# New order tables and PSUM banks for all engines of a layer-norm, attention and gated-FFN kernel

## The diff under test

Every table of HEAD, PERIOD and TAIL is replaced: the same units with the same operations and waits stand in another order on each engine, some of them a step earlier or later, and TensorE's units take other banks. No function is changed. Units moved between steps show as another number of batches ahead (statistics of x `la 3 0` to `la 2 0` in PERIOD, `dn 0 1` to `dn 1 1`).

```diff
 HEAD = dict(
     sp=table("""
-        rw 0 0, xr 0 0, ld 1 0, xd 0 0, xd 0 1, lt 1 0, ld 2 0, lm 1 0, fl 0 0, lc 1 0, ls 0 0, ls 0 1, lm 2 0, ld 3 0, lc 2 0,
-        ls 0 2, ls 0 3, xd 1 0, xd 1 1, lt 2 0, mt 0 0, ld 4 0, lm 3 0, lc 3 0, ls 1 0, ls 1 1, mt 0 1, pv 0 0, zr 0 0, pv 0 1,
-        od 0 0, or 0 0, ob 0 0, ls 1 2, ls 1 3, pv 0 2, mt 1 0, zr 0 1, xd 2 0, xd 2 1, pv 0 3, od 0 1, or 0 1, ob 0 1, ls 2 0,
-        ls 2 1, pv 1 0, mt 1 1, op 0 0, op 0 1"""),
+        xd 0 0, xd 0 1, ld 1 0, lt 1 0, ld 2 0, ls 0 0, lm 1 0, ls 0 1, lc 1 0, rw 0 0, ls 0 2, xd 1 0, ls 0 3, xd 1 1, lm 2 0,
+        xr 0 0, fl 0 0, mt 0 0, ls 1 0, ls 1 1, lt 2 0, lc 2 0, mt 0 1, pv 0 0, pv 0 1, od 0 0, ls 1 2, or 0 0, ls 1 3, zr 0 0,
+        ob 0 0, xd 2 0, pv 0 2, ld 3 0, zr 0 1, xd 2 1, pv 0 3, mt 1 0, od 0 1, or 0 1, ob 0 1, mt 1 1, lt 3 0, ls 2 0, ls 2 1,
+        op 0 0, op 0 1"""),
...
     pe=table("""
-        tr 0 0 7, tr 0 1 6, qa 0 0 01, qa 0 1 23, gm 0 0 7, gm 0 1 6, v 0 0 7, qk 0 0, v 0 1 7, ga 0 0 45, ga 0 1 01, gg 0 0,
-        gg 0 1, ga 0 2 67, gg 0 2, ga 0 3 01, gg 0 3, sm 0 0 45, mk 0 0, sm 0 1 67, mk 0 1, qk 0 1, sm 0 2 45, mk 0 2, if 0 0,
-        sm 0 3 67, mk 0 3, sm 0 4 45, mk 0 4, sm 0 5 23, mk 0 5, ga 0 4 67, ga 0 5 45, sm 0 6 23, mk 0 6, gg 0 4, sm 0 7 01,
...
+        tr 0 0 2, tr 0 1 0, gm 0 0 5, v 0 0 3, v 0 1 0, qa 0 0 12, ga 0 0 45, qk 0 0, gg 0 0, ga 0 1 67, gg 0 1, ga 0 2 12, gg 0 2,
+        qa 0 1 34, qk 0 1, ga 0 3 12, gg 0 3, sm 0 0 56, gm 0 1 7, mk 0 0, sm 0 1 34, mk 0 1, ga 0 4 01, gg 0 4, ga 0 5 56,
+        sm 0 2 34, mk 0 2, gg 0 5, dn 0 0 7, sm 0 3 45, mk 0 3, sm 0 4 01, sm 0 5 23, mk 0 4, mk 0 5, v 1 0 6, sm 0 6 01, mk 0 6,
+        sm 0 7 23, mk 0 7, sm 0 8 45, mk 0 8, sm 0 9 01, mk 0 9, dn 0 1 6, sm 0 10 45, mk 0 10, sm 0 11 01, mk 0 11, sm 0 12 23,
+        v 1 1 7, mk 0 12, mt 0 0 01, qa 1 0 45, sm 0 13 01, mk 0 13, sm 0 14 67, mk 0 14, qk 1 0, sm 0 15 12, mk 0 15, st 0 0 67,
+        st 0 1 23, sm 0 16 01, mk 0 16, st 0 2 67, sm 0 17 45, mk 0 17, st 0 3 23, ga 1 0 01, sm 0 18 67, mk 0 18, st 0 4 45,
+        sm 0 19 23, mk 0 19, gg 1 0, st 0 5 67, sm 0 20 45, mk 0 20, sm 0 21 23, mk 0 21, pv 0 0 7, mt 0 1 45, sm 1 0 23, mk 1 0,
+        st 0 6 01, sm 1 1 45, mk 1 1, sm 1 2 67, if 0 0, mk 1 2, st 0 7 23, ga 1 1 01, sm 1 3 45, mk 1 3, sm 1 4 23, st 0 8 67,
+        mk 1 4, gg 1 1, sm 1 5 45, mk 1 5, st 0 9 23, ga 1 2 67, gg 1 2, sm 1 6 23, st 0 10 45, pv 0 1 0, mk 1 6, st 0 11 67,
+        qa 1 1 45, sm 1 7 23, mk 1 7, sm 1 8 67, st 0 12 01, mk 1 8, qk 1 1, st 0 13 01, sm 1 9 23, mk 1 9, ga 1 3 67, gg 1 3,
...

 PERIOD = dict(
     sp=table("""
-        zr 0 0, lt 2 0, ld 4 0, xr 0 0, lm 3 0, pv 0 1, lc 3 0, od 0 0, or 0 0, ob 0 0, ls 1 2, ls 1 3, mt 1 0, pv 0 2, zr 0 1,
-        xd 2 0, xd 2 1, pv 0 3, od 0 1, or 0 1, ob 0 1, ls 2 0, ls 2 1, pv 1 0, mt 1 1, op 0 0, op 0 1"""),
+        pv 0 0, zr 0 0, ld 3 0, xr 0 0, lm 2 0, lc 2 0, pv 0 1, od 0 0, ls 1 2, or 0 0, ls 1 3, ob 0 0, mt 1 0, xd 2 0, zr 0 1,
+        pv 0 2, lt 3 0, xd 2 1, pv 0 3, od 0 1, or 0 1, ob 0 1, ls 2 0, ls 2 1, mt 1 1, op 0 0, op 0 1"""),
     pool=table("""
-        st 0 5, hs 0 5, st 0 6, st 0 7, la 3 0, st 0 8, st 0 9, lb 2 0, hs 1 0, hs 1 1, st 0 10, st 0 11, st 0 12, st 0 13,
-        st 0 14, on 0 0, st 0 15, hs 1 2, st 0 16, st 0 17, st 0 18, st 0 19, hs 1 3, hs 1 4, st 1 0, st 1 1, st 1 2, st 1 3,
-        st 1 4, on 0 1, op 0 0, op 0 1"""),
+        st 0 7, st 0 8, st 0 9, la 2 0, st 0 10, st 0 11, hs 1 1, st 0 12, st 0 13, hs 1 2, lb 2 0, st 0 14, st 0 15, st 0 16,
+        st 0 17, st 0 18, on 0 0, st 0 19, hs 1 3, hs 1 4, hs 1 5, st 1 0, st 1 1, st 1 2, st 1 3, st 1 4, st 1 5, st 1 6, on 0 1,
+        hs 2 0, op 0 0, op 0 1"""),
     act=table("""
-        st 0 8, st 0 9, gg 1 1, v 1 1, hs 1 0, hs 1 1, dn 0 1, pv 0 1, st 0 10, st 0 11, st 0 12, qk 1 1, st 0 13, st 0 14, gg 1 2,
-        st 0 15, mt 1 0, gg 1 3, hs 1 2, os 0 0, pv 0 2, st 0 16, st 0 17, st 0 18, gg 1 4, st 0 19, gg 1 5, lx 2 0, hs 1 3,
-        hs 1 4, st 1 0, hs 1 5, dn 1 0, pv 0 3, st 1 1, v 2 0, st 1 2, st 1 3, st 1 4, st 1 5, qk 2 0, st 1 6, gg 2 0, os 0 1,
-        pv 1 0, mt 1 1, st 1 7"""),
+        st 0 8, st 0 9, v 1 0, v 1 1, st 0 10, gg 1 1, st 0 11, gg 1 2, hs 1 1, pv 0 1, st 0 12, st 0 13, hs 1 2, st 0 14, qk 1 1,
+        st 0 15, gg 1 3, st 0 16, gg 1 4, gg 1 5, mt 1 0, lx 2 0, pv 0 2, st 0 17, st 0 18, st 0 19, dn 1 0, hs 1 3, os 0 0,
+        hs 1 4, hs 1 5, st 1 0, pv 0 3, st 1 1, st 1 2, st 1 3, st 1 4, st 1 5, st 1 6, qk 2 0, gg 2 0, pv 1 0, st 1 7, os 0 1,
+        dn 1 1, hs 2 0, mt 1 1"""),
...
     pe=table("""
-        st 0 9 23, ga 1 1 45, gg 1 1, sm 1 0 01, sm 1 1 23, mk 1 0, mk 1 1, sm 1 2 67, mk 1 2, v 1 1 4, dn 0 1 5, sm 1 3 01,
-        sm 1 4 23, sm 1 5 67, mk 1 3, mk 1 4, mk 1 5, pv 0 1 4, st 0 10 01, sm 1 6 23, mk 1 6, sm 1 7 45, mk 1 7, sm 1 8 67,
-        mk 1 8, st 0 11 01, qa 1 1 23, st 0 12 45, sm 1 9 01, mk 1 9, qk 1 1, st 0 13 45, st 0 14 01, ga 1 2 67, gg 1 2,
-        sm 1 10 45, mk 1 10, ga 1 3 23, st 0 15 01, gg 1 3, mt 1 0 45, pv 0 2 6, st 0 16 01, ga 1 4 23, st 0 17 45, st 0 18 67,
-        gg 1 4, st 0 19 01, ga 1 5 45, sm 1 11 67, mk 1 11, gg 1 5, sm 1 12 01, mk 1 12, dn 1 0 2, sm 1 13 01, sm 1 14 67,
-        st 1 0 34, mk 1 13, mk 1 14, pv 0 3 5, st 1 1 01, sm 1 15 34, sm 1 16 67, mk 1 15, mk 1 16, v 2 0 5, st 1 2 01, sm 1 17 23,
-        st 1 3 67, mk 1 17, qa 2 0 45, sm 1 18 01, st 1 4 23, st 1 5 67, mk 1 18, qk 2 0, sm 1 19 23, st 1 6 01, mk 1 19,
-        ga 2 0 67, gg 2 0, sm 1 20 01, mk 1 20, sm 1 21 23, mk 1 21, pv 1 0 5, st 1 7 01, mt 1 1 23, op 0 0 4, op 0 1 7, st 1 8 01"""))
+        v 1 0 6, v 1 1 7, sm 1 0 01, mk 1 0, sm 1 1 23, ga 1 1 45, st 0 10 67, mk 1 1, gg 1 1, sm 1 2 01, mk 1 2, st 0 11 67,
+        ga 1 2 23, gg 1 2, sm 1 3 01, sm 1 4 67, mk 1 3, mk 1 4, pv 0 1 4, st 0 12 01, sm 1 5 67, mk 1 5, st 0 13 45, qa 1 1 23,
+        sm 1 6 01, sm 1 7 45, mk 1 6, mk 1 7, st 0 14 67, qk 1 1, sm 1 8 01, mk 1 8, st 0 15 67, ga 1 3 45, gg 1 3, st 0 16 01,
+        sm 1 9 67, mk 1 9, ga 1 4 23, gg 1 4, sm 1 10 01, mk 1 10, ga 1 5 67, gg 1 5, mt 1 0 01, pv 0 2 5, st 0 17 01, st 0 18 23,
+        st 0 19 67, dn 1 0 4, st 1 0 01, sm 1 11 23, mk 1 11, sm 1 12 67, mk 1 12, pv 0 3 5, st 1 1 23, sm 1 13 01, mk 1 13,
+        sm 1 14 67, st 1 2 45, mk 1 14, st 1 3 23, sm 1 15 01, mk 1 15, st 1 4 45, sm 1 16 67, mk 1 16, st 1 5 23, st 1 6 01,
+        sm 1 17 45, mk 1 17, qa 2 0 67, sm 1 18 23, sm 1 19 01, mk 1 18, mk 1 19, sm 1 20 45, mk 1 20, qk 2 0, ga 2 0 23, gg 2 0,
+        sm 1 21 01, mk 1 21, pv 1 0 5, st 1 7 67, st 1 8 23, dn 1 1 4, st 1 9 01, mt 1 1 67, op 0 0 5, op 0 1 7"""))

 TAIL = dict(
     sp=table("""
-        zr 0 0, xr 0 0, pv 0 1, od 0 0, or 0 0, ob 0 0, ls 1 2, ls 1 3, pv 0 2, zr 0 1, mt 1 0, pv 0 3, od 0 1, or 0 1, pv 1 0,
-        mt 1 1, ob 0 1, zr 1 0, pv 1 1, od 1 0, op 0 0, or 1 0, op 0 1, pv 1 2, ob 1 0, zr 1 1, xr 1 0, pv 1 3, od 1 1, or 1 1,
-        ob 1 1, op 1 0, op 1 1"""),
+        pv 0 0, pv 0 1, od 0 0, or 0 0, ls 1 2, ob 0 0, ls 1 3, mt 1 0, pv 0 2, zr 0 0, pv 0 3, od 0 1, or 0 1, pv 1 0, mt 1 1,
+        ob 0 1, xr 0 0, pv 1 1, od 1 0, or 1 0, pv 1 2, zr 0 1, ob 1 0, pv 1 3, od 1 1, or 1 1, zr 1 0, op 0 0, op 0 1, ob 1 1,
+        zr 1 1, xr 1 0, op 1 0, op 1 1"""),
...
     pe=table("""
...
-        st 1 6 45, pv 1 0 7, mt 1 1 01, st 1 7 23, st 1 8 45, dn 1 1 6, st 1 9 01, st 1 10 23, st 1 11 45, pv 1 1 7, st 1 12 01,
-        st 1 13 23, st 1 14 45, op 0 0 6, op 0 1 7, st 1 15 01, st 1 16 23, pv 1 2 6, st 1 17 01, st 1 18 23, st 1 19 45, pv 1 3 7,
-        op 1 0 6, op 1 1 01"""))
...
+        st 1 7 01, mt 1 1 67, st 1 8 23, st 1 9 01, pv 1 1 7, st 1 10 23, st 1 11 67, st 1 12 12, st 1 13 34, st 1 14 67,
+        st 1 15 12, pv 1 2 5, st 1 16 01, st 1 17 23, op 0 0 7, st 1 18 56, st 1 19 12, pv 1 3 5, op 0 1 5, dn 1 1 7, op 1 0 6,
+        op 1 1 34"""))
```

More of the change, by code:

```diff
@@ L63 @@
+        xr 0 0, fl 0 0, mt 0 0, ls 1 0, ls 1 1, lt 2 0, lc 2 0, mt 0 1, pv 0 0, pv 0 1, od 0 0, ls 1 2, or 0 0, ls 1 3, zr 0 0,
+        ob 0 0, xd 2 0, pv 0 2, ld 3 0, zr 0 1, xd 2 1, pv 0 3, mt 1 0, od 0 1, or 0 1, ob 0 1, mt 1 1, lt 3 0, ls 2 0, ls 2 1,
+        op 0 0, op 0 1"""),
     pool=table("""
-        la 0 0, wt 0 1, wt 0 2, wt 0 5, la 1 0, la 2 0, lb 1 0, hs 0 0, hs 0 1, hs 0 2, hs 0 3, hs 0 4, hs 0 5, lb 2 0, st 0 0,
-        la 3 0, st 0 1, st 0 2, st 0 3, st 0 4, st 0 5, st 0 6, hs 1 0, hs 1 1, st 0 7, st 0 8, st 0 9, st 0 10, st 0 11, st 0 12,
@@ L66 @@
-        st 0 13, st 0 14, on 0 0, st 0 15, hs 1 2, st 0 16, st 0 17, st 0 18, st 0 19, hs 1 3, hs 1 4, st 1 0, st 1 1, st 1 2,
-        st 1 3, st 1 4, on 0 1, op 0 0, op 0 1"""),
+        la 0 0, wt 0 1, wt 0 2, wt 0 5, la 1 0, hs 0 0, la 2 0, hs 0 1, hs 0 2, lb 1 0, hs 0 3, hs 0 4, hs 0 5, st 0 0, st 0 1,
+        st 0 2, st 0 3, st 0 4, st 0 5, st 0 6, st 0 7, st 0 8, st 0 9, hs 1 0, st 0 10, lb 2 0, st 0 11, st 0 12, hs 1 1, st 0 13,
```

(52 more changed lines are left out.)

32 lines of the change are left out of this document (17 added, 15 removed).

## What the kernel has to compute

```python
# x: 16 x 512 x 256, H = 16 heads of D = 16, HIDDEN = 768, causal
xn = _layernorm(x, axis=-1)                      # eps 1e-5, no scale and shift
q, k, v = (proj(Wq), proj(Wk), proj(Wv))         # of xn, split in heads
scores = jnp.einsum('bhsd,bhtd->bhst', q, k)     # -inf above the diagonal
attn = jax.nn.softmax(scores / sqrt(D), axis=-1)
out = jnp.einsum('bhst,bhtd->bhsd', attn, v)     # heads merged
s = jnp.einsum('bse,fe->bsf', out, Wo)
h = silu(xn @ wg.T) * (xn @ wu.T)                # int32 weights in -127..127, times 1/127
g = _silu(h @ wd.T)
x = x + s * g
```

## Where the time went without the edit

| | us |
|---|---|
| median of 3 runs | 987.51 (983.58 to 990.51) |
| profiled execution | 996.96 |
| its span | 995.0 |
| TensorE matmul busy | 892.3 (90%) |
| weight loads busy | 709.7 (71%) |
| VectorE busy | 711.3 (71%) |
| ScalarE busy | 566.8 (57%) |
| GpSimd busy | 494.0 (50%) |
| mean granted clock of TensorE | 0.976 |

### One profiled run, no edit

The page is one execution under the profiler, slowest core; times in us unless marked ns, Lnnn a source line. Parts: engine busy times, 40 slices in busy tenths (PEclk is TensorE's granted clock), DMA queues, the critical chain, the costliest instruction groups (busy, mean ns, idle before and its releaser), DMA issues.

```text
span 995.0 us, 26608 instructions
## 1 busy us (share of the span) xinstructions
PE 892.3 (90%) x11052; PEld 709.7 (71%) x11052; DVE 711.3 (71%) x916; ACT 566.8 (57%) x763; POOL 494.0 (50%) x681
## 2 busy tenths in 40 slices
...
GB/s 245 189 150 100 132 171 178 148 135 153 174 153 153 194 131 153 144 183 156 151 192 131 155 151 182 155 162 177 125 160 152 162 150 150 150 141 80 99 107 73
DMA packets 89930, 150.47 MB, mean 151 GB/s; under 512 B 14800, under 2 KB 36816, under 8 KB 89680
## 3 DMA queue, kind: packets, MB, share of 16 engines
...
## 4 chain that ended last, share of the span: by engine, by line
PE 54%; DMA 13%; issue 12%; DVE 10%; ACT 5%; POOL 5%; SPq 1%; ACTq 0%; DVEq 0%; POOLq 0%
PE bank L264 19%; PE bank L377 13%; PE bank L611 8%; DMA o_reciprocals<-scratch_r 7%; PE bank L518 6%; PE bank L579 5%; POOL o_compact L652 4%; DMA scratch_r<-sum_reciprocals 3%; DVE row_max L541 3%; ACT probs L587 2%; ACT o L617 2%; DVE stats L295 2%; PE bank L531 2%; DVE var L303 1%; POOL probs L594 1%
## 5 line engine op out<-in xcount | busy, mean ns | idle before, releaser
L541 DVE TENSOR_REDUCE row_max<-bank 128x2 f32<-128x768 f32 (+3 forms) x352 | 381.2, 1122 | 62.7 <-PE bank L531 62.1
L587 ACT ACTIVATE probs<-bank 128x1024 f32<-128x1024 f32 x320 | 316.7, 1027 | 93.4 <-PE bank L579 92.8
L594 POOL TENSOR_SCALAR_AFFINE_SELECT probs<-probs 128x256 f32<-128x256 f32 (+1 forms) x448 | 189.0, 440 | 162.4 <-ACT probs L587 158.2
L377 PE MATMUL bank<-xt_hi,wgu_hi 64*128 64x256 f32 x1536 | 195.5, 285 | 0.8 <-DVE row_max L541 0.4
L377 PE MATMUL bank<-xt_lo,wgu_hi 64*128 64x256 f32 x1536 | 189.8, 277 | 0.0
L477 POOL TENSOR_TENSOR h_lo<-gated,h_hi 128x512 fp32r<-128x512 f32 x96 | 128.7, 1354 | 86.9 <-ACT h_hi L474 86.9
L579 PE MATMUL bank<-q_stack,k_stack 64*128 64x512 f32 (+3 forms) x1024 | 140.6, 348 | 23.0 <-ACT o L617 17.2
L377 PEld LDWEIGHTS bank<-xt_hi,wgu_hi 64*128 64x128 f32 x1536 | 156.5, 187 | 3.7 <-ACT probs L587 2.6
L377 PEld LDWEIGHTS bank<-xt_lo,wgu_hi 64*128 64x128 f32 x1536 | 156.3, 187 | 0.6
L611 PE MATMUL bank<-probs,v 128*17 128x512 f32 (+3 forms) x2048 | 150.6, 434 | 3.4 <-POOL probs L594 3.2
L518 PE MATMUL bank<-k_stack,q_stack 64*128 64x128 f32 (+3 forms) x1024 | 136.7, 340 | 8.1 <-ACT o L617 5.2
...
## 6 DMA issues: line engine op xcount, KB each, us to landing
...
x_again<-x SPq DMA_DIRECT2D x16, 512.0 KB, 5.8
...
```

The lines of the kernel that those rows point to most:

```text
L377: last = nc.tensor.matmul(PS[:, m, at], r(W[w][a][low:low + STACK, c, col:col + P]), r(XT[b][low:low + STACK, c, xs]), start=c == 0 and n ...
L541: signal(e.tensor_reduce(rows, scores, axis=AX.X, op=ALU.max), "d_sm")
L587: signal(e.activation(PR[:, (SCORES * beta + k) % SLOTS, :, :], both(banks), ACT.Exp, scale=SCALE_S), "d_ex")
L594: last = e.affine_select(out=diag, in_=diag, compare_op=ALU.is_ge, fill=0.0, base=0, pattern=[[0, many], [1, P]], channel_multiplier=-1)
```

## Measured

Change in run time: -4.1%.

The changed kernel takes 946.66 us (946.42 to 946.84, 4 runs), the kernel before 987.07 us beside it: a ratio of 0.9591, 95% interval 0.9557 to 0.9625. The profiled executions differ by more, spans of 995.0 and 944.7 us, because the traced execution of before took 996.96 us, 9.9 us above that median. The times of before spread over 7 us in these 4 runs, and over more in 25 later ones, from 986.63 us (mean granted clock 0.983) to 1008.57 us (0.973); the times after spread over 0.4 us. How the 9.9 us that this is above the 40.4 us of the medians are spread over them is not measured.

A forecast was written before the change was run, and what follows sets the result against it. TensorE was taken as the bound. Waits -22, tail -4.5 and head +5.5 summed to -21 us, so 966.5, shaded to 968 us, 8 times in 10 between 954 and 987.

The forecast's parts named there:

- That TensorE bounds the kernel: Middle of the kernel: TensorE is busy 56.91 of 60 us, so only its idle time and own work can move.
- The two waits: TensorE's waits on the output's transfers: 21.2 us for o_lo over 14 batches, 17.2 and 5.2 for ScalarE's copy of o.
- half of them saved, about -22, since in-order queues turn some into other waits: Of 43.6 us of TensorE waits for o_lo and the copy of o, half counted as saved, about -22 us.
- The caution: In-order queues turn some of the 43.6 us of removed waits into other waits, so only half was counted.
- The tail: TAIL: `dn 1 1` (3.03 us) and `op 0 1` (half of 3.10) fill the wait for the last chain, -4.5 us.
- The head: HEAD: `if` comes later, +6.5 us; `xd` ahead of `rw` and filled early gaps give perhaps 1 back.
- The price of the branch: HEAD: two `dn` units and three gate units do the third product: 2 x 1.5 and 3 x about 1.2, +6.5 us.
- the 1 us for filled gaps: HEAD: putting `xd` ahead of `rw` and filling early gaps gets perhaps 1 us back.
- The way to the other side: PERIOD: x statistics two batches ahead, not three; GpSimd holds masks, PE waits 1.2 us per period; about 1005 us; slower 0.10.

## Looking back

### Why the prediction missed: right places, too little of them, and the clock left out

The prediction named 968 us with a range of 954 to 987; the kernel took 946.66 us, 40.4 us less than the 987.07 of before.

**The main cause.** The kernel was slowed by the output's chain of transfers (store of o, loads, reciprocals, their store and broadcast load), which held up the strictly ordered queues of GpSimd, ScalarE, TensorE and DMA. In the new order the readers of the chain stand behind its landing, or behind work that TensorE needs sooner, and no hole has opened elsewhere. TensorE's idle time in the 13 periods fell from 47.3 to 7.8 us, the time that the clock lost in them from 10.2 to 0 us; 6.4 us of longer busy time go off, which makes the 43.3 us by which the traced periods became shorter (the two traces differ by 50.3 us, the medians by 40.4, since the traced run of before was a long one). Two trials in the new order show that the gain hangs on these places: with only the second down product put back behind the output projection, so that this waits again, the kernel took 989.81 us, where the kernel before took 991.87 beside it (ratio 0.9973); with only the first half's product and split put back early on GpSimd and ScalarE, 1003.74 us (1.0225 of before). They do not show that these places are enough: in the old order the same moves gained nothing, as told below.

**That TensorE bounds the kernel** was right: it was busy for 92 to 99% of every 60 us between 100 and 880 us, before and after.

**The two waits** (43.6 us over the batches: of the output projection for o_lo, the low part of the normalised output, and of the score banks for ScalarE's copy of o) were the right ones, and "half of them saved, about -22, since in-order queues turn some into other waits" was the step that failed. After, under 2 us of them are left outside the end, and TensorE's whole idle time in the periods fell by 39.5 us. The caution holds for single moves, in the old order: moving only ScalarE's split of the first half later took its wait away and gained nothing (ratio 0.9993), moving only the down product cleared the wait for o_lo and cost 1.1%, both together cost 0.7%, with waits for row maxima (25.3 us) and for the stacks (9.7 us) in their place. It failed for the change as a whole. That also puts other work into the holes left and sends the stacks' copies ahead of the chain in the DMA queue; but a trial in the old order with both moves, these copies ahead and one filler among the scores took 5.2% more than before, so what lets the whole order keep the gain is not taken apart. A whole new order can't be priced by what one of its moves would do.

**The clock was no term of the sum.** The table of before gave its mean, 0.976, and the prediction did not use it. In the periods it cost 10.2 us before and nothing after. With the down product put back, the clock fell to 1.2 GHz at 9 of 12 waits for o_lo, for 15.4 us in all; with the early split, 27.3 us on top of 28.3 us of idle time. One of these falls: TensorE was busy for all but 0.07 us of the 6.9 us up to 478.90 us, waited for 0.44 us and, 0.27 us later, for 0.88 us, and then came 4 us at a mean clock of 0.57: 4 x 0.43 = 1.7 us lost for 1.3 us of waiting. The Trainium skill, TensorE: Matmul & The Clock Gate, under "A second HAM failure mode: psum-queue depth-cycling", describes a bf16 kernel in which frequent short idle times between groups of matmuls that cycle through PSUM banks are enough to make the clock swing between its two levels. These traces agree: in the periods of all these runs the longest wait at a fall is 0.7 to 3.0 us. The Trainium skill, TensorE: Matmul & The Clock Gate, under "Terms", has the loss as the throttled time times one minus the clock's share; here 54.6 us at half rate make 27.3, and the busy time rose by 27.8 (703.89 to 731.67).

**The tail** (-4.5 us by filler behind the last `pv`) was right: the single wait at the end went from 15.0 to 9.3 us, TensorE's idle time behind batch 13 from 26.8 to 22.2, and the time there from 100.1 to 94.2. (Of the 40 slices of before the last is at 20% too, not only the first.)

**The head** (+6.5 us for a later branch, less 1 for filled gaps) was wrong in sign. The price of the branch was about right: the third products left out before are done, 72 matmuls more (11052 to 11124), and TensorE's busy time up to the first batch's output rose by 3.7 us (111.31 to 115.04), although two falls of the clock, 3.4 us, had gone: some 7.1 us at the full clock for the 6.5 priced. But the 1 us for filled gaps was too little: its idle time there fell by 4.9 us (28.6 to 23.7), and with the two falls the output is ready 1.1 us sooner.

**The way to the other side** (statistics of x one batch closer, GpSimd held by their transfers) did not come about. The hold is there, but in the DMA queue alone: it waits 51.5 us, in 13 waits, for the statistics' store to land, against 2.0 us in one before. Neither GpSimd nor TensorE has a wait for them in the trace.

What the new banks do by themselves was not tried. With the old banks the new order would wait on itself in a circle: a score unit (`sm 1 6`) would take the banks of the second half's projection (`qa 1 1`), which come free only by `qk 1 1` behind it.
